# Field products on one core: batches 128t to 128t+127 as tile t, and stores that end at tile ends

### What is the reference?

```python
x = jnp.reshape(inputs, (-1, 50, 32))                      # 512 batches, 50 fields, 32 elements
proj = jnp.einsum('bfe,feg->bfg', x, bilinear_kernel)      # bilinear_kernel: 50 x 32 x 32
out = proj[:, :, None, :] * x[:, None, :, :]               # 512 x 50 x 50 x 32
return out.reshape(512, 50 * 50, 32)
```

### What was edited?

Tile t now holds batches 128t to 128t+127, one batch per partition, so partition p has batches p, 128+p, 256+p and 384+p. In DRAM the x rows (6400 bytes) and output rows (320,000 bytes) of one partition's four tiles are no longer neighbours. The load of x for tiles 1 to 3 therefore comes as three rows of 6400 bytes per partition instead of one of 19200. Each store must lie within one tile: the list of chunks is changed so that one ends at fields 50, 100, 150 and 200, and still none wraps around the ring of 27. There are 38 chunks instead of 37, of up to 10 fields instead of 9.

```diff
--- before.py
+++ after.py
@@ -8,8 +8,11 @@
 BANKS = 6
 IN_FLIGHT = 8
 CHUNKS = [1, 1, 1, 1, 2, 2, 2, 2, 2, 3, 3, 3, 4,
-          4, 4, 5, 5, 6, 3,
-          7, 7, 8, 5] + [9] * 13 + [2]
+          4, 4, 5, 5, 5, 4,
+          6, 6, 7, 8,
+          9, 10, 8,
+          9, 9, 9, 8, 7, 6, 6,
+          9, 9, 9, 6, 5]
 
 
 def spans(counts):
@@ -31,7 +34,7 @@
     lots = list(spans(LOTS))
     chunks = list(spans(CHUNKS))
     assert TILES * P == B and lots[-1][1] == FIELDS and chunks[-1][1] == FIELDS
-    assert all(a // RING == (b - 1) // RING for a, b in chunks)
+    assert all(a // RING == (b - 1) // RING and a // F == (b - 1) // F for a, b in chunks)
 
 
     cuts = sorted({a for a, _ in lots} | {a for a, _ in chunks} | set(range(0, FIELDS, F)) | {FIELDS})
@@ -43,9 +46,9 @@
     def times_stored(c):
         return 16 * (c // IN_FLIGHT + 1)
 
-    x_rows = x.rearrange("(p t) f e -> p (t f e)", p=P)
+    x_rows = x.rearrange("(t p) f e -> p t (f e)", p=P)
     w_rows = w.rearrange("f e g -> e f g")
-    out_rows = out.rearrange("(p t) q e -> p (t q e)", p=P)
+    out_rows = out.rearrange("(t p) q e -> t p (q e)", p=P)
 
     with ExitStack() as ctx:
         def sb(name, shape):
@@ -85,10 +88,11 @@
 
             @block.sync
             def _(sp):
-                sp.dma_start(x_sb[:, 0:HEAD], x_rows[:, 0:HEAD]).then_inc(x_head_loaded, 16)
-                sp.dma_start(x_sb[:, HEAD:ROW], x_rows[:, HEAD:ROW]).then_inc(x_tile_loaded, 16)
+                sp.dma_start(x_sb[:, 0:HEAD], x_rows[:, 0, 0:HEAD]).then_inc(x_head_loaded, 16)
+                sp.dma_start(x_sb[:, HEAD:ROW], x_rows[:, 0, HEAD:ROW]).then_inc(x_tile_loaded, 16)
                 sp.dma_start(w_fields[:, 4:F, :], w_rows[:, 4:F, :]).then_inc(w_loaded, 16)
-                sp.dma_start(x_sb[:, ROW:TILES * ROW], x_rows[:, ROW:TILES * ROW]).then_inc(x_loaded, 16)
+                sp.dma_start(x_sb[:, ROW:TILES * ROW].rearrange("p (t c) -> p t c", c=ROW),
+                             x_rows[:, 1:TILES, :]).then_inc(x_loaded, 16)
 
                 for c, (a, b) in enumerate(chunks):
                     if c >= IN_FLIGHT:
@@ -96,7 +100,8 @@
                         sp.wait_ge(stored[c % IN_FLIGHT], times_stored(c - IN_FLIGHT))
                     sp.wait_ge(filled, pieces_until[b])
                     slot = a % RING
-                    sp.dma_start(out_rows[:, a * ROW:b * ROW],
+                    t, first = a // F, a % F
+                    sp.dma_start(out_rows[t, :, first * ROW:(first + b - a) * ROW],
                                  ring[:, slot * ROW:(slot + b - a) * ROW]).then_inc(stored[c % IN_FLIGHT], 16)
 
                 for c in range(len(chunks) - IN_FLIGHT, len(chunks)):
```

### Where does the old version spend its time?

One profiled execution on the slowest core, in us unless ns is written; L12 is line 12 of the kernel. 1 busy time (PEld: TensorE's weight loads), 2 busy tenths in 40 slices (PEclk: granted clock), 3 DMA queues, 4 the chain that ended last, 5 costly groups with the idle time before them and its releaser, 6 DMA issues.

```text
span 394.0 us, 1569 instructions
## 1 busy us (share of the span) xinstructions
PE 142.2 (36%) x600; PEld 110.4 (28%) x600; DVE 339.3 (86%) x78; ACT 30.1 (8%) x52; POOL 0.7 (0%) x6
## 2 busy tenths in 40 slices
PE   5995443535253434434352524422522300000000
PEld 3873323324242423233242423322422300000000
DVE  3999999999999999999999999898988989893000
ACT  3121010100001010101010010100000000000000
POOL 0000000000000000000000000000000000000000
DMA  8999999999999999999999999999999999999995
GB/s 289 415 429 435 435 429 442 433 424 442 422 453 437 438 413 434 456 421 456 404 450 450 398 456 440 409 450 427 433 444 427 433 450 404 450 444 409 444 439 231
DMA packets 7398, 167.41 MB, mean 425 GB/s; under 512 B 2272, under 2 KB 2272, under 8 KB 3040
## 3 DMA queue, kind: packets, MB, share of 16 engines
q1 hardware_dynamic: 7248, 167.31, 98.9%
q10 hardware_dynamic: 144, 0.02, 0.0%
HBM read 3.48 MB, written 163.84 MB: 425 GB/s over the span
## 4 chain that ended last, share of the span: by engine, by line
DVE 48%; DMA 32%; issue 10%; PE 1%; SPq 0%; DVEq 0%
DVE ring L130 48%; DMA out_dram<-ring 31%; DMA x_sb<-in_r_inputs_dram 1%; PE proj_ps L177 1%; PE xT_ps L163 1%; SPq L97 0%; DVEq L125 0%; DVEq L122 0%
## 5 line engine op out<-in xcount | busy, mean ns | idle before, releaser
L130 DVE TENSOR_TENSOR ring<-x_sb,proj_ps 128x6400 f32<-128x6400 f32 (+3 forms) x78 | 339.3, 4422 | 20.0 <-DMA out_dram<-ring 13.4
L177 PE MATMUL proj_ps<-w_sb,xT 32*128 32x32 f32 x400 | 94.6, 396 | 168.7 <-DVE ring L130 168.7
L177 PEld LDWEIGHTS proj_ps<-w_sb,xT 32*128 32x128 f32 x400 | 88.9, 323 | 191.0 <-issue 190.6
L163 PE MATMUL xT_ps<-ident,x_sb 128*32 128x128 f32 x200 | 51.7, 414 | 4.4 <-DMA x_sb<-in_r_inputs_dram 4.4
L148 ACT COPY xT<-xT_ps 32x512 f32<-32x512 f32 (+2 forms) x51 | 28.8, 566 | 270.1 <-PE xT_ps L163 270.1
L163 PEld LDWEIGHTS xT_ps<-ident,x_sb 128*32 128x32 f32 x200 | 21.5, 128 | 13.8 <-issue 4.4
L148 ACT ACT_TABLE_LOAD x1 | 1.3, 1283 | 1.2 <-PEq L204 1.2
L109 POOL TENSOR_SCALAR_AFFINE_SELECT ident<-ident 128x128 f32<-128x128 f32 x1 | 0.3, 292 | 0.2 <-POOL ident L107 0.2
L107 POOL MEMSET ident<- 128x128 f32 x1 | 0.2, 204 | 0.3 <-POOLq L204 0.3
L204 POOL MEMSET const-bfloat16-1.0<- 128x1 bf16 x1 | 0.1, 101 | 0.0
L204 POOL MEMSET const-uint8-127<- 128x1 uint8 x1 | 0.1, 101 | 0.0
## 6 DMA issues: line engine op xcount, KB each, us to landing
out_dram<-ring SPq DMA_DIRECT2D x13, 7200.0 KB, 35.6
out_dram<-ring SPq DMA_DIRECT2D x3, 4000.0 KB, 16.9
out_dram<-ring SPq DMA_DIRECT2D x2, 5600.0 KB, 20.7
out_dram<-ring SPq DMA_DIRECT2D x6, 1600.0 KB, 10.3
out_dram<-ring SPq DMA_DIRECT2D x4, 2400.0 KB, 12.3
out_dram<-ring SPq DMA_DIRECT2D x3, 3200.0 KB, 14.1
out_dram<-ring SPq DMA_DIRECT2D x1, 6400.0 KB, 23.0
out_dram<-ring SPq DMA_DIRECT2D x1, 4800.0 KB, 18.1
```

Of the source, the lines that this page charges most:

```text
L130: nc.vector.tensor_tensor(out=ring[:, slot * ROW:(slot + fields) * ROW].rearrange("p (i j e) -> p i j e", i=fields, e=E), in0=x_sb[:, x_co ...
L163: last = nc.tensor.transpose(xT_ps[:, half + i * P:half + (i + 1) * P], x_sb[:, (a + i) * E:(a + i + 1) * E], ident[:, :])
L177: last = nc.tensor.matmul(proj_ps[:, bank + i * E:bank + (i + 1) * E], xT[:, half + i * P:half + (i + 1) * P], w_sb[:, f * E:(f + 1) * E], ...
```

### How fast was the old version?

| what | value |
|---|---|
| time, median of 3 (lowest to highest) | 396.27 us (395.84 to 396.47) |
| the profiled execution, time / span | 396.05 us / 394.0 us |
| VectorE busy | 339.3 us (86%) |
| TensorE matmul / weight load busy | 142.2 us (36%) / 110.4 us (28%) |
| ScalarE busy | 30.1 us (8%) |
| share of the 16 DMA engines, queue of loads and stores | 98.9%, 167.31 MB |
| granted TensorE clock | 1.00 |

### What was predicted before the run?

Bound by stores: 167.31 MB at 434 GB/s is 385.5 us, the rest of the 394.0 us span being start and end; with nothing added for the change, it predicted 396.1 us, 8 times in 10 between 394.2 and 398.5.

### What happened to the run time?

Run time stayed within half a per cent, up by 0.23%.

The changed kernel takes 396.99 us (median of 12, 396.87 to 397.18) against 396.15 us before (median of 12, 395.84 to 396.75): ratio 1.0023, 95% interval 1.0015 to 1.0031. It is slower by 0.84 us. The profiled execution took 397.18 us, with a span of 395.1 us instead of 394.0 us.

The account below looks back on a forecast made before the run.

Parts of the forecast that it names:

- no change: Whole kernel: time stays within 0.2% of before, chance 0.45, against 0.29 for faster and 0.26 for slower.
- bound by its DMA: Steady stretch: stores keep the DMA full, 1.89 us for one field against 1.70 us of VectorE.
- the new chunks never let the DMA run dry: Chunk of 10 behind field 90: VectorE fills it in 17.0 us, with a lead of some 23 us.
- the strongest reason to be slower: Output stores: writes to rows 320,000 bytes apart 1% slower, 3.9 us more, 400.1 us; slower overall had chance 0.26.
- the stores gain one issue: Store list: one more issue, 128 rows of thousands; bytes, first 13 stores and VectorE's work unaltered.
- 384 more DMA rows: Load of x for tiles 1 to 3: 384 rows of 6400 bytes instead of 128 of 19200, less than 0.5 us.

Follow-up runs that it names:

- the second set: The unedited changed kernel taken again against the kernel before, on the chip that also ran three of the experiments: 396.67 us against 396.08 us, ratio 1.0008.

### Why was the prediction wrong?

The prediction gave 396.1 us and "no change" as the likeliest case; measured were 396.99 us, inside its range of 394.2 to 398.5 us but slower by 0.84 us, ratio 1.0023 (1.0015 to 1.0031). The range is five times as wide as the change, so that it held says little.

- **Right: the kernel is bound by its DMA.** Before and after the change the 16 DMA engines are full from about 12 us to 384 us, at about 434 GB/s, and VectorE ends 30 us or more before the stores do. It now waits 17.9 us instead of 13.4 us for ring space, and that costs nothing.
- **Right: the new chunks never let the DMA run dry.** In every stretch of 50 us after the start the share is 0.99 or more.
- **Right: the strongest reason to be slower, a lower rate for output rows 320,000 bytes apart instead of 1,280,000, is not there.** It would have cost in every stretch; between 50 and 350 us the changed kernel moved 434 GB/s on the mean (435, 432, 439, 432, 430, 438) like the kernel before. Of the measured slowdown nothing arises there.
- **Wrong: the step that set the new list of chunks at nothing, "the stores gain one issue".** It looked at the bytes, the rows and the queue, and not at the program that issues them. This is the main cause that the runs show, 0.34 of the 0.84 us: with the new list the sync queue takes 0.43 us instead of 0.135 us from its last branch to the next instruction, and 0.79 us instead of 0.44 us from its last wait to the end, and nothing hides that. All four profiles with that list have it and none of the five without. The list alone, in the old layout, took 396.45 us against 396.08 us; the interval of that comparison (0.9990 to 1.0015) would allow no difference, and the trace carries the finding. The size of the last store is not what does it: with the last two stores made into one of 11 fields, rows of 70400 bytes, the kernel took 396.12 us against 396.14 us and the end stayed short. Why the step behind the branch is slow stays open. It goes with the queue's program and not simply with its length: with 38 stores it is slow, with 36, 37 and 71 it is not. The Trainium skill, "Runtime: NRT & Kernel Launch", section "Instruction fetch mechanics", says that a taken branch to code outside the window already fetched stalls until a DMA fetch has brought that code in. The traces do not bear this out: they list fetches of code among the DMA packets elsewhere, four of 16384 bytes in the kernel before, but none between the branch and the next instruction in any of the nine profiles. In the changed kernel the step lies at 394.38 to 394.81 us; the stretch around it has a DMA share of 0.00. No run here moved the code alone.

```profile
394.00:395.00 1.00, 0.00 (x0) 0.00 (x0) 0.00 (x0) 0.00 (x0) 0.00 (x0) 1.00 0.00 0
```

- **Too small: 384 more DMA rows.** The prediction said "less than 0.5 us" and then added nothing to the sum. With 4352 more rows in the stores, 272 for each engine, the kernel took 398.62 us against 396.06 us: 9.4 ns for a row (6 to 13 by the interval), so 0.23 us for the 24 more rows on each engine. With the 0.34 us at the end this makes 0.57 us. The kernel that has both short x rows and the new list, but the old DRAM layout, took 0.50 us more than before (396.56 against 396.06 us, ratio 1.0010, 1.0001 to 1.0020). With the short x rows alone it took 396.10 us against 396.08 us (0.9980 to 1.0008), too wide to see the 0.15 us of their 16 rows for each engine.
- **Open: what is left, 0.27 us in the first set of runs and 0.02 us in the second.** The kernel before does not differ so between the two sets (396.15 and 396.08 us); the changed one does (396.99 and 396.67 us). Both profiles of the changed kernel moved less in the first 12 us, 287 and 284 GB/s, than the kernel before (303) and all other kernels tried (295 to 306). Against the kernel before that is worth 0.44 and 0.53 us, and no later stretch up to 384 us makes it up. It does not come from the new stores: the kernel that has only x in the new layout issues the same loads, and had moved 264 GB/s at 8 us, where the changed kernel had moved 245 and 241, with its first store issued at 7.7 us. With x alone in the new layout the kernel took 396.34 us against 396.08 us, a difference inside its interval. Three kernels that start with exactly the program of before had 295, 303 and 306 GB/s up to 12 us, so single profiles differ by about 0.3 us there; and the second set leaves only 0.02 us although its profile starts as low. Whether the layout costs anything at all is not settled.

### What carries over to other kernels?

When a queue is full all the time, count what cannot hide in it: the rows, each at its fixed price times the rows of one engine, and the instructions behind the last wait. A kernel's own list of transfers also sets the length of its issuing engine's program, and the end of an unrolled one can take some tenths of a us more: 0.34 us with 38 stores here, and nothing with 36, 37 or 71, so only the trace tells. Before a difference of 0.2% is put down to data movement, compare in both traces the last wait, the last branch and the end.

### What did the hardware show beyond that?

- Between these two distances of the rows in DRAM the DMA showed no difference: 128 rows 320,000 or 1,280,000 bytes apart are written at 434 GB/s alike.
- The time of one row of a store in its engine is almost exact: 244 ns for 6400 bytes, 479 for 12800, 1185 for 32000 and 2126 for 57600 (medians of the trace's packets), that is 9 ns and 36.8 ns for each 1000 bytes. The loads at the start are less regular: some rows of 6400 bytes took up to 1.1 us.
- A row of 70400 bytes went out as two packets of 35200.
- The 16 engines do not end together. In the kernel before 16 rows are in flight at 389.5 us, 5 at 390.5 and one at 392.5; from 384.0 us to the end of the last row at 393.0 an engine is busy 6.5 of the 9.0 us on the mean (summed from the row times), so the last engine ends some 2.5 us after the mean of all. In the one profile with stores of 3 fields it was 4.7 us, and that execution took 400.04 us, 1.4 us above the median of its kernel. The profiles also show fetches of code of 16384 bytes, 0.9 us each, among the DMA packets of the run. That they make the last engine late is not shown: the profile of the short x rows alone has five of them instead of four, and its last engine was late by 2.5 us as well.
